# An int8 feed-forward layer behind a LoRA projection: the second weight's loads in halves, the labels' load later, the last output unit in two halves

## What was changed

The 16 loads of 1 MB of the second weight become 32 loads of 512 KB, each set alone behind a load of the first weight. The labels' load, which the LoRA gather waits for, moves behind the load of stream block 4. The last output unit becomes two units of 256 columns, each with its own 16 matmuls, two VectorE operations and a store, both in the same quarter and token tile.

```diff
+    w2_half_at = {A_AT - RAW + n: divmod(n, 2) for n in range(4)}
+    w2_half_at.update({A_AT + 1: (2, 0), A_AT + 2: (2, 1)})
+    for i, (kind, j) in piece_at.items():
+        if kind == "mult" and j + W2_RAW < NB:
+            w2_half_at.update({i: (j + W2_RAW, 0), i + 1: (j + W2_RAW, 1)})
...
-    out_units = [(q, t) for t in range(NT) for q in range(2)] + [(q, t) for q in range(2, NQ) for t in range(NT)]
+    whole = [(q, t) for t in range(NT) for q in range(2)] + [(q, t) for q in range(2, NQ) for t in range(NT)]
+    out_units = [(q, t, 0, BANK) for q, t in whole[:-1]]
+    out_units += [(*whole[-1], h * BANK // 2, (h + 1) * BANK // 2) for h in range(2)]
...
-            def load_w2(j):
+            def load_w2(j, h):
                 if j >= W2_RAW:
                     sp.wait_ge(w2_scaled, j - W2_RAW + 1)
-                sp.dma_start(w2_raw[:, j % W2_RAW, :, :, :].rearrange("p g n i -> p (g n i)"), w2[j]
-                             ).then_inc(w2_loaded[j % W2_RAW], DMA)
+                pairs = slice(h * PAIRS // 2, (h + 1) * PAIRS // 2)
+                sp.dma_start(w2_raw[:, j % W2_RAW, pairs, :, :].rearrange("p g n i -> p (g n i)"),
+                             w2[j, :, h * D // 2:(h + 1) * D // 2]).then_inc(w2_loaded[j % W2_RAW], DMA)
...
             load_x(1)
-            sp.dma_start(labels[:, :], label).then_inc(label_loaded, DMA)
...
                 load_w(i)
+                if i == LEAD + 1:
+                    sp.dma_start(labels[:, :], label).then_inc(label_loaded, DMA)
             for i in range(len(x_after) - RAW, STREAM):
-                if i == A_AT - RAW:
-                    load_w2(0)
-                if i == A_AT - 3:
-                    load_w2(1)
                 if i + RAW < STREAM and i + RAW >= len(x_after):
                     load_w(i + RAW)
-                if i == A_AT + 1:
-                    load_w2(2)
-                if piece_at.get(i, ("", 0))[0] == "mult" and piece_at[i][1] + W2_RAW < NB:
-                    load_w2(piece_at[i][1] + W2_RAW)
+                if i in w2_half_at:
+                    load_w2(*w2_half_at[i])
...
             def w2_top(j):
-                dve.wait_ge(w2_loaded[j % W2_RAW], DMA * (j // W2_RAW + 1))
+                dve.wait_ge(w2_loaded[j % W2_RAW], 2 * DMA * (j // W2_RAW + 1))
...
             def finish(n):
-                q, t = out_units[n]
-                cols = slice(q * BANK, (q + 1) * BANK)
+                q, t, lo, hi = out_units[n]
+                cols = slice(q * BANK + lo, q * BANK + hi)
+                part = result[n % RESULTS][:, lo:hi]
...
             def out_unit(n):
-                q, t = out_units[n]
+                q, t, lo, hi = out_units[n]
...
                 for c in range(C):
-                    last = mm(out_bank(n)[:, :], y_turned[t][:, c, :], w2_ints[:, q, c, :],
+                    last = mm(out_bank(n)[:, lo:hi], y_turned[t][:, c, :], w2_ints[:, q, c, lo:hi],
                               start=c == 0, stop=c == C - 1)
```

More of the change, by code:

```diff
@@ L247, in _ @@
                 sp.dma_start(x_again[t][:, :], x[t * P:(t + 1) * P, :]).then_inc(x_again_loaded[t], DMA)
-            for n, (q, t) in enumerate(out_units):
+            for n, (q, t, lo, hi) in enumerate(out_units):
                 sp.wait_ge(result_ready, n + 1)
-                sp.dma_start(out[t * P:(t + 1) * P, q * BANK:(q + 1) * BANK], result[n % RESULTS][:, :]
+                sp.dma_start(out[t * P:(t + 1) * P, q * BANK + lo:q * BANK + hi], result[n % RESULTS][:, lo:hi]
                              ).then_inc(result_stored[n % RESULTS], DMA)
@@ L440, in finish @@
                     dve.wait_ge(result_stored[n % RESULTS], DMA * (n // RESULTS))
-                v.scalar_tensor_tensor(out=result[n % RESULTS][:, :], in0=out_bank(n)[:, :],
+                v.scalar_tensor_tensor(out=part, in0=out_bank(n)[:, lo:hi],
                                        scalar=y_scale[:, t:t + 1], in1=w2_scale[:, cols], op0=ALU.mult, op1=ALU.mult
@@ L445, in finish @@
                 dve.wait_ge(x_again_loaded[t], DMA)
-                v.tensor_tensor(result[n % RESULTS][:, :], result[n % RESULTS][:, :], x_again[t][:, cols], ALU.add
+                v.tensor_tensor(part, part, x_again[t][:, cols], ALU.add
                                 ).then_inc(result_ready, 1)
```

## The computation

```python
# x (8, 512, 2048); weight and ffn weight (2048, 2048); lora_A (5, 2048, 32); lora_B_w (2048, 32); all float32
def cond(x, weight, lora_A, lora_B_w, labeler_index):
    result = einsum('bsd,od->bso', x, weight)
    low = einsum('bsd,bdr->bsr', x, lora_A[labeler_index])
    return result + einsum('bsr,or->bso', low, lora_B_w) * 0.5

def quantize(x):                      # by row, symmetric
    scale = clip(max(abs(x), axis=-1, keepdims=True), 1e-8) / 127
    return clip(round(x / scale), -128, 127).astype(int8), scale

def ffn(x, weight):
    w_int8, w_scale = quantize(weight)
    x_int8, x_scale = quantize(x)
    return matmul(x_int8.astype(int32), w_int8.T.astype(int32)) * x_scale * w_scale.T

out = x + ffn(cond(x, ...), ffn_weight)
```

## The kernel as it stood

| | |
|---|---|
| time, median of 3 | 261.96 us (261.64 to 263.09) |
| profiled execution | 260.79 us |
| its spans, 8 cores | 256.5 to 259.0 us (slowest: core 1) |
| TensorE busy, core 1 | 248.2 us (96%) |
| VectorE, ScalarE, GpSimd busy | 186.7, 96.8, 20.8 us |
| granted TensorE clock, all 40 slices | 0.9 or more of full |
| TensorE waits after its first matmul, by core | 0 to 1.6 us in all |
| DMA in 30 to 42 us of core 1 | 287 GB/s, busy share 0.99 |
| DMA in 206.3 to 254.7 us of core 1 | 77 GB/s, busy share 0.20 |

### Its profile

One profiled execution on the slowest core, in us unless ns is written; L12 is line 12 of the kernel. 1 busy time (PEld: TensorE's weight loads), 2 busy tenths in 40 slices (PEclk: granted clock), 3 DMA queues, 4 the chain that ended last, 5 costly groups with the idle time before them and its releaser, 6 DMA issues.

```text
span 259.0 us, 2973 instructions; the slowest of 8 cores (256.5 to 259.0 us)
## 1 busy us (share of the span) xinstructions
PE 248.2 (96%) x1138; PEld 181.3 (70%) x1138; DVE 186.7 (72%) x216; ACT 96.8 (37%) x123; POOL 20.8 (8%) x29
## 2 busy tenths in 40 slices
PE   0999999999999999999999999999999999999993
PEld 0788876568888888888888888888886644444441
DVE  2535466978797987997987976897278559997442
ACT  3625442217636245654244275211546302022000
POOL 0510000200100300301101100020000000200000
PEclk9999999999999999999999999999999999999999
DMA  7789999955849859679588488522469622111222
GB/s 157 247 228 252 238 279 314 299 163 182 221 143 287 232 147 266 201 197 274 169 236 240 145 247 226 167 91 68 134 163 302 228 81 84 59 70 74 84 81 81
DMA packets 17518, 47.64 MB, mean 184 GB/s; under 512 B 2080, under 2 KB 2080, under 8 KB 14944
## 3 DMA queue, kind: packets, MB, share of 16 engines
q1 hardware_dynamic: 17424, 47.19, 62.1%
q0 software_dynamic: 80, 0.26, 0.3%
HBM read 43.25 MB, written 4.19 MB: 183 GB/s over the span
## 4 chain that ended last, share of the span: by engine, by line
PE 92%; DMA 5%; DVE 1%; SPq 1%; ACT 0%; issue 0%
PE bank L572 21%; PE bank L489 21%; PE bank L490 21%; PE bank L491 21%; DMA w_raw<-w 3%; PE bank L528 3%; DMA x_raw<-x_turned 2%; PE bank L488 1%; PE bank L558 1%; PE bank L498 1%; PE bank L501 1%; PE bank L504 0%; PE bank L535 0%; SPq L210 0%; DVE result L441 0%; DVE w_split L366 0%
## 5 line engine op out<-in xcount | busy, mean ns | idle before, releaser
L489 PE MATMUL bank<-w_split,x_split 128*128 128x512 f32 x252 | 98.5, 391 | 0.5 <-DVE w_split L366 0.5
L491 PE MATMUL bank<-w_split,x_split 128*128 128x512 f32 x252 | 98.1, 389 | 0.0
L490 PE MATMUL bank<-w_split,x_split 128*128 128x512 f32 x252 | 98.1, 389 | 0.0
L297 ACT ACTIVATE w_split<-w_raw 128x512 fp32r<-128x512 f32 x68 | 43.0, 632 | 98.4 <-PE bank L491 72.7
L366 DVE TENSOR_TENSOR w_split<-w_raw,w_split 128x512 fp32r<-128x512 f32 x64 | 43.8, 684 | 45.6 <-ACT w_split L297 45.4
L572 PE MATMUL bank<-w_ints,y_turned 128*128 128x512 bf16 x256 | 55.7, 379 | 0.0
L489 PEld LDWEIGHTS bank<-w_split,x_split 128*128 128x128 f32 x252 | 47.3, 188 | 12.0 <-DVE w_split L366 1.4
L491 PEld LDWEIGHTS bank<-w_split,x_split 128*128 128x128 f32 x252 | 47.3, 188 | 9.9
L490 PEld LDWEIGHTS bank<-w_split,x_split 128*128 128x128 f32 x252 | 47.3, 188 | 9.7
L572 PEld LDWEIGHTS bank<-w_ints,y_turned 128*128 128x128 bf16 x256 | 24.9, 98 | 29.5
L303 ACT ACTIVATE w_ints<-w_ints 128x2048 bf16<-128x2048 int16 x16 | 30.4, 1902 | 26.9 <-DVE w_ints L403 26.9
(11 more groups left out here) (42 smaller groups left out, 75.9 us busy)
## 6 DMA issues: line engine op xcount, KB each, us to landing
w_raw<-w SPq DMA_DIRECT2D x68, 256.0 KB, 5.1
w_raw<-w SPq DMA_DIRECT2D x16, 1024.0 KB, 7.2
x_raw<-x_turned SPq DMA_DIRECT2D x16, 256.0 KB, 4.8
x_again<-x SPq DMA_DIRECT2D x4, 1024.0 KB, 8.2
out<-result SPq DMA_DIRECT2D x16, 256.0 KB, 2.2
labels<-label SPq DMA_DIRECT2D x1, 0.5 KB, 5.7
a_raw<-lora_a,a_row POOLq DMA_INDIRECT x1, 5.3
```

The lines of the kernel that those rows point to most:

```text
L297: copy(w_split[:, i % SPLIT, 0, :], w_raw[:, i % RAW, :], ACT.Copy).then_inc(w_high_ready, 1)
L489: mm(bank[:, :], x_split[:, t, 0, c, :], w_split[:, s, 0, :], start=c == 0, stop=False)
L490: mm(bank[:, :], x_split[:, t, 0, c, :], w_split[:, s, 1, :], start=False, stop=False)
L491: return mm(bank[:, :], x_split[:, t, 1, c, :], w_split[:, s, 0, :], start=False, stop=False)
```

## Forecast, written ahead of the run

The prediction took TensorE to bound the kernel nearly from end to end. It took 0.5 us (wait) + 0.8 (tail) - 0.2 (short matmuls) = 1.1 us off 261.96, giving 260.9 us, range 260.0 to 261.9.

## Timing with the edit

New time over old: 0.9913, so faster.

The changed kernel takes 259.67 us (median of 11 runs, the lowest 259.15) against 261.96 us: a ratio of 0.9913 with a 95% interval of 0.9894 to 0.9933. That is 2.3 us less. Three runs went much slower, two of 11 after (279.72 and 282.72 us, two cores of each at a granted clock of 0.88 to 0.89) and one of 11 before (295.78 us); the ratios, the spreads and the counts of runs with a low clock at the end leave such runs out.

The account below looks back on a forecast made before the run.

Parts of the forecast that it names:

- TensorE bounds from end to end: Slowest core: TensorE runs from 5.9 to 254.65 us, waiting only 0.5 us in all; only that wait and the tail can change.
- The wait, taken at 0.5 us: TensorE's two waits for a split block of the first weight, behind a slow load issued at 31.24 us; 0.5 us off.
- 1.7 us: Estimated worth of 0.5 MB less ahead of a first-weight block at 287 GB/s; more than the listed waits, so not used.
- Halves, each set singly, put 0.5 MB less ahead of a block: Among the second weight's 1 MB loads: halves set singly leave 0.5 MB less ahead of a first-weight block, about 1.7 us.
- The labels' load, taken at nothing: Moving it out of the first few loads gains nothing: the first wait is for x block 0, issued ahead of it.
- The tail, 0.8 us less: Behind the last matmul: VectorE 0.76 and 0.69 us become 0.43 and 0.40, the store 2.2 becomes about 2.0; 0.8 us less.
- 0.2 us for short matmuls: Allowance for extra cost of the last unit's 32 half-width matmuls, about 108 ns each: 0.2 us.
- The way to slower: Second weight's later loads stall VectorE before the next split, TensorE waits some 2 us more: about 263.5 us; slower by over 0.5%: 0.07.

## Review

### Why the prediction was right in sign and too small

The forecast was 260.9 us, a gain of 1.1 us, in a range of 260.0 to 261.9 us. The kernel measured 259.67 us, a gain of 2.3 us, faster than the whole range.

**The main cause.** Of the gain, some 0.8 us is the shorter tail. The larger part comes from the start: block 12 of the first weight was loaded behind 1 MB of the second weight, which is not wanted until later, and TensorE ran dry waiting for it. With the whole 1 MB loads 0 and 1 of the second weight each merely moved behind one block of the first, the kernel took 261.15 us against 262.56 us (ratio 0.9934, 0.9902 to 0.9965). With the loads halved but left at their places it took 262.50 us against 261.97 us (1.0026, 1.0002 to 1.0051). So the order of the loads made that gain, and their size did not. Block 12's load took 8.7 to 9.1 us from issue to landing, mean of eight cores, in the four kernels that kept the old order, and 5.2 to 6.0 us in the profiles of those with the new one.

**TensorE bounds from end to end: right.** Between the LoRA down product and the first transpose both kernels take 148.76 or 148.77 us on every core. Nothing there could change.

**The wait, taken at 0.5 us: right that TensorE waited for this block, wrong in size, and this is the step that failed.** Taken at 0.5 us, it measured 1.0 us with the loads of the second weight alone halved and moved, and 1.4 us with them alone moved whole. The forecast took the listed waits of one core in one profile. Three things made the term larger.
- The profiled execution took 260.79 us where the median was 261.96 us, and its waits were small ones: 4.71 us of idle time of TensorE in 30 to 46.6 us, summed over eight cores. Profiles of kernels that kept the old order had 7.39 us (only the last unit halved), 5.42 us (only the labels' load moved) and 10.78 us (the second weight's loads halved at their old places), and waits for a split block of up to 2.3 us in all on a core.
- The time is that of the slowest of eight cores, and these stalls spread them. Over 17 runs before and 6 after on one chip the mean core gained 1.63 us but the slowest 2.45 us, and the standard deviation of the cores' spans fell from 1.1 to 0.6 us. Of the kernels with one part alone, only those with the new order of loads narrowed it.
- A stall costs more than the wait that is listed for it. The slowest core of the profile before has 0.5 us of such waits, but took 38.62 us from its first matmul to the LoRA product, and core 2, with no such wait, 37.38 us: 1.24 us. Up to 28 us the two lose nearly the same; 1.16 us of the difference arises after it. The matmuls of the slowest core around its longest wait show how (start us, us, engine, line):

```profile
40.88 0.39 PE L491 MATMUL bank<-w_split,x_split 128*128 128x512 f32 x1
41.64 0.50 PE L489 MATMUL bank<-w_split,x_split 128*128 128x512 f32 x1 [0.37 <-DVE w_split L366]
41.97 0.39 PE L490 MATMUL bank<-w_split,x_split 128*128 128x512 f32 x1
```

In a dense stretch matmuls start 0.23 us apart and overlap; here the two steps are 0.76 and 0.33 us, so a wait listed as 0.37 us cost about 0.63 us.

The size could be read from the profile before: its two cores without a wait for a split block took 37.38 and 37.46 us from the first matmul to the LoRA product, the six others 38.47 to 39.48 us, and 0.97 to 1.53 us of that were lost behind 28 us. The forecast also worked out 1.7 us, 0.5 MB at the 287 GB/s that core 1 moved in 30 to 42 us, and then cut it to the wait of one core. That 1.7 us lies near the gain by luck, since it is made of the wrong bytes, as the next point says.

**Halves, each set singly, put 0.5 MB less ahead of a block: wrong in its cause.** For block 12, the one that was late, the new order puts the whole megabyte behind it, and the kernel that only did this to whole loads had the gain. By 1 MB at the same 287 GB/s the block would come an estimated 3.7 us sooner; its load took 3.1 us less. Not all of that reached TensorE, which can win back no more than it had lost: the two kernels with the loads moved alone were 1.0 and 1.4 us faster. Whether halves add something to the new order is open: halved and moved, the loads gave a ratio of 0.9964, whole and moved 0.9934, and the intervals overlap.

The Trainium skill, DMA: Bandwidth & Descriptors, section Two DMAs through the same engine are not ordered, says that descriptors in one queue of a DMA engine start in order. The trace agrees: on core 3 before, the block issued behind 1 MB landed after 9.22 us, with the DMA engines 0.87 busy from 31 to 40.3 us, and on each of the eight cores it landed 0.6 to 1.5 us after the load of 1 MB ahead of it. The Trainium skill, Perfetto Trace Analysis, section DMA Optimizations, says that splitting may let the whole task end sooner where the DMA engines are generally idle. Here they were not (0.89 to 1.01 busy in 30 to 46.6 us before, by core), and halves at the old places brought no gain (1.0026), which agrees.

**The labels' load, taken at nothing: right within the measurement.** With this load moved alone the kernel took 262.30 us against 262.56 us (ratio 0.9989, 0.9967 to 1.0011).

**The tail, 0.8 us less 0.2 us for short matmuls: right, the allowance too large.** Over eight cores the tail went from 4.13 to 3.30 us, 0.83 us. The last stretch of matmuls went from 48.36 to 48.40 us, 0.04 us. With the tail alone the kernel took 261.87 us against 262.56 us, an interval that by itself still holds no change.

**The way to slower.** The forecast named VectorE waiting for the second weight's later loads, and TensorE some 2 us behind it. The first half came true, the second did not: in the kernel after, VectorE waits 1.5 to 4.6 us on each core for these loads (on core 3 between 41 and 48 us), where before it waited for none of them. TensorE went on: on seven of eight cores it did not idle at all in 30 to 46.6 us.

**What is open.** The parts alone add up to 1.95 us, together they gave 2.41 us on the same chip. The intervals allow both a plain sum and an interplay by way of the slowest core. The profiles after still have cores that wait 0.8 us for a split block; what delays these is not shown.

### What to carry to other kernels

When one queue carries a stream that the bounding engine eats at once and a second stream with slack, set each big load of the second behind the block of the first that will be missed, and try that before cutting loads into pieces. Where eight cores are measured by the slowest, compare the cores that stall with those that do not, from one landmark to the next, in place of adding up the listed waits of one core. If the profiled time lies under the median, expect the usual run to hold more of the stall than the profile lists. The bytes that really leave the place ahead of the late block, over the rate, tell how much sooner it can come, and not what is gained. A last unit in two halves takes about half of the vector time off the tail, here 0.8 us with the store; its short matmuls cost 0.04 us.

### What the runs showed of the hardware

A stall of TensorE can be paid twice. With the halves at the old places, the two cores that waited 2.1 us for block 12 ran at a granted clock of 0.50 (1.2 GHz instead of 2.4 GHz) for about 3 us soon after, with matmuls 0.43 us apart instead of 0.23 us; the three cores that waited 1.4 to 1.6 us there stayed at 1.00. At half rate 3 us of matmuls hold 1.5 us of work, so by this estimate the fall costs about 1.5 us more. The Trainium skill, TensorE: Matmul & The Clock Gate, section Part 1, has these two rates and ties them to how busy TensorE was of late; the trace agrees: only 1.00 and 0.50 are held from one stretch of 1 us to the next, and 0.83 and 0.96 stand where it changes.

The fall of the clock also shows in the runs that were only timed. Over the whole run the two cores above had a mean clock of 0.993. A core whose mean clock is 0.995 or less appears in 5 of 32 and in 4 of 17 runs of the kernel before, and is the slowest core in 7 of these 9; with the whole change it appears in none of 15, and with whole loads one place later in none of 9. Most runs of the kernel before don't have it, so it widens the spread more than it moves the median.

The listed clock does not show every slow stretch. The first 7 to 11 matmuls of every core of the kernel before also start 0.43 us apart, and the rows list a granted clock of 1.00 there.
